# Centroid smoothing and 1x1 convolution on one core: a second PSUM tile and four load places in the first image, and row numbers copied one step ahead on GpSimd

**Profiler page.** The page is one execution under the profiler, slowest core; times in us unless marked ns, Lnnn a source line. Parts: engine busy times, 40 slices in busy tenths (PEclk is TensorE's granted clock), DMA queues, the critical chain, the costliest instruction groups (busy, mean ns, idle before and its releaser), DMA issues.

```text
span 4062.9 us, 93634 instructions
## 1 busy us (share of the span) xinstructions
PE 3889.2 (96%) x26630; PEld 3414.9 (84%) x26630; DVE 3780.7 (93%) x7226; ACT 3131.6 (77%) x7689; POOL 2519.9 (62%) x3097
## 2 busy tenths in 40 slices
PE   7789999999999999999999999999999999999967
PEld 6778888888888888888888888888888888888744
DVE  5589999999999999999999999999999999999865
ACT  3368788888888888888888888888888888888766
POOL 0066665666666576666666666576666657666676
PEclk8899999999999999999999999999999999999998
DMA  2256666666666666666666666676666666666544
GB/s 86 82 174 215 203 213 201 218 208 210 210 203 216 205 213 210 207 211 203 215 210 209 211 201 217 196 222 209 210 209 205 215 201 217 208 208 211 181 155 148
DMA packets 378262, 807.42 MB, mean 199 GB/s; under 512 B 49712, under 2 KB 50304, under 8 KB 378240
## 3 DMA queue, kind: packets, MB, share of 16 engines
q1 hardware_dynamic: 279168, 537.28, 41.6%
q0 software_dynamic: 99072, 269.88, 21.7%
HBM read 537.22 MB, written 269.75 MB: 199 GB/s over the span
## 4 chain that ended last, share of the span: by engine, by line
PE 52%; DVE 26%; issue 14%; POOL 3%; DMA 2%; DVEq 1%; ACT 1%; POOLq 0%; ACTq 0%; SPq 0%
PE conv_ps L464 12%; PE sim_ps L439 12%; PE yt_ps L430 7%; PE xt_ps L452 7%; PE conv_ps L469 6%; DVE blend L388 5%; DVE blend L345 5%; PE sum_bank L414 4%; PE sum_bank L416 4%; POOL blend L241 3%; DVE y_lo L352 3%; DVE tied L369 3%; DVE best_rank L373 3%; DVE best L367 2%; DVE rank L371 2%
## 5 line engine op out<-in xcount | busy, mean ns | idle before, releaser
L241 POOL DMA_INDIRECT blend<-centre_table,rows x2048 | 2118.9, 1035 | 894.6 <-issue 482.0
L439 PE MATMUL sim_ps<-class_t,stage 128*128 128x80 f32 x8192 | 988.7, 274 | 2.3 <-issue 1.5
L439 PEld LDWEIGHTS sim_ps<-class_t,stage 128*128 128x128 f32 x8192 | 965.6, 194 | 5.1 <-issue 4.5
L281 ACT ACTIVATE square<-blend 128x256 bf16<-128x256 f32 x2048 | 827.9, 405 | 121.5 <-DVE blend L345 93.4
L291 ACT ACTIVATE image<-xt_ps 128x1024 f32 (+1 forms) x512 | 525.8, 1027 | 459.8 <-PE xt_ps L452 459.6
L388 DVE SCALAR_TENSOR_TENSOR blend<-blend,alpha,image 128x256 f32<-128x256 f32 x2048 | 853.7, 479 | 27.3 <-ACT alpha L286 27.3
L464 PE MATMUL conv_ps<-y_hi,w_hi 128*128 128x512 f32 x2048 | 856.1, 418 | 7.6 <-ACT y_hi L276 7.5
L268 ACT ACTIVATE result<-conv_ps,bias 128x512 f32<-128x512 f32 x1024 | 648.1, 684 | 274.7 <-PE conv_ps L469 274.5
L464 PE MATMUL conv_ps<-y_hi,w_lo 128*128 128x512 f32 x2048 | 812.9, 397 | 0.0
L338 DVE TENSOR_TENSOR x_lo<-xt_ps,x_hi 128x1024 fp32r<-128x1024 f32 x512 | 623.4, 1218 | 83.0 <-ACT x_hi L295 83.0
L430 PEld LDWEIGHTS yt_ps<-ident,blend 128*128 128x128 f32 x4096 | 443.2, 141 | 303.9 <-DVE blend L388 226.7
(11 more groups left out here) (48 smaller groups left out, 3596.8 us busy)
## 6 DMA issues: line engine op xcount, KB each, us to landing
stage<-in_x_dram SPq DMA_DIRECT2D x512, 512.0 KB, 4.5
out_dram<-result SPq DMA_DIRECT2D x512, 512.0 KB
blend<-centre_table,rows POOLq DMA_INDIRECT x2048
centre_table<-centre POOLq DMA_DIRECT2D x16, 80.0 KB, 2.0
blend<-in_L_conv_fc_w_dram SPq DMA_DIRECT2D x1, 256.0 KB, 2.8
blend<-in_L_conv_centroids_dram SPq DMA_DIRECT2D x1, 80.0 KB, 1.9
bias<-in_L_conv_fc_b_dram SPq DMA_DIRECT2D x1, 1.0 KB, 2.6
```

Source lines behind the costliest of these rows:

```text
L241: pool.indirect_dma_start(blend[:, u, t, :], None, table, bass.IndirectOffsetOnAxis(rows[:, u, t:t + 1], 0)).then_inc(s_gather[u], 16)
L281: nc.scalar.activation(square[:, t], blend[:, (u + 2) % U, t], ACT.Square, accum_out=distance[:, u % 2, t:t + 1]).then_inc(s_dist, 1)
L439: last = nc.tensor.matmul(sim_ps[:, t, :], stage[:, u % 2, k, t * P:(t + 1) * P], class_t[:, k, :], start=(k == 0), stop=(k == KC - 1))
```

**Starting point.**

| what | value |
|---|---|
| time, median of 3 | 4056.44 us |
| profiled execution, its own time | 4064.73 us |
| its span in the trace | 4062.9 us |
| mean granted clock of PE | 0.987 |
| 60 to 90 us (first image): busy PE, DVE, ACT, POOL | 23.90, 14.95, 9.51, 0.00 of 30 us; clock 0.77 |
| 800 to 1200 us: the same | 395.29, 391.35, 323.38, 253.62 of 400 us; clock 1.00 |
| 3800 to 3950 us (last image): the same | 113.34, 101.76, 98.58, 102.54 of 150 us; clock 0.97 |

**Task.**

```python
sim = einsum('bchw,nc->bnhw', l2_normalize(features, axis=1), l2_normalize(centroids, axis=1))
idx = argmax(sim, axis=1)                      # class of each pixel
mask = one_hot(idx, 80, axis=1)
sum_x = einsum('bnhw,bchw->bnc', mask, features)
count = sum(mask, axis=(2, 3))[:, :, None]
cent = sum_x / maximum(count, 1.0)             # one table of 80 centres for each image
delta = einsum('bnhw,bnc->bchw', mask, cent) - features
alpha = exp(-mean(square(delta), axis=1, keepdims=True))
x = features + alpha * delta
out = relu(einsum('bchw,oc->bohw', x, fc_w[:, :, 0, 0]) + fc_b[None, :, None, None])
```

**Change tried.** Two things are changed. In the first image, where no block is yet transposed into yt_ps, odd steps put their transposes into yt_ps in place of xt_ps, and blocks are loaded into four places (the two of `stage`, and two of `blend`) in place of two; the transposes of block i then wait for x_lo of block i-2 in place of i-1. On GpSimd, each step of gathers copies the row numbers of the step after it, in one copy (two where a new image begins), and then issues its own four gathers with row numbers copied a step before.

```diff
@@ -30,6 +30,7 @@
     TOTAL = B * BLOCKS
 
 
+    ROWS = BLOCKS - 1
     GATHER = BLOCKS
     BLEND = BLOCKS + 2
     CONV = BLOCKS + 3
@@ -97,11 +98,11 @@
         s_setup_act = sem("s_setup_act")
         s_setup_dve = sem("s_setup_dve")
         s_setup_pe = sem("s_setup_pe")
-        s_load = [sem(f"s_load{n}") for n in range(2)]
+        s_load = [sem(f"s_load{n}") for n in range(U)]
         s_gather = [sem(f"s_gather{n}") for n in range(U)]
         s_store = [sem(f"s_store{n}") for n in range(2)]
         s_table = sem("s_table")
-        s_rows = [sem(f"s_rows{n}") for n in range(2)]
+        s_rows = sem("s_rows")
         s_sim = sem("s_sim")
         s_xt = sem("s_xt")
         s_best = sem("s_best")
@@ -170,12 +171,43 @@
         def nth(b, j, u):
             return b * BLOCKS + j * U + u
 
+        def alone(b, j, u):
+
+            return live(b, j, u, 0) and not live(b, j, u, CONV)
+
+        def first_image(b):
+            return isinstance(b, int) and b == 0
+
+        def stage_of(b, u):
+
+            if first_image(b) and u >= 2:
+                return blend[:, u].rearrange("p t c -> p (t c)").rearrange("p (k n) -> p k n", k=KC)
+            return stage[:, u % 2]
+
+        def xt_of(b, j, u):
+
+            if alone(b, j, u) and u % 2:
+                return yt_ps[:, :, :].rearrange("p k n -> p (k n)").rearrange("p (t c) -> p t c", t=T)
+            return xt_ps[:, :, :]
+
+        def before(b, j, u):
+
+            if u:
+                return b, j, u - 1
+            if isinstance(j, int) and j == 0:
+                return (b - 1 if isinstance(b, int) else b), GROUPS - 1, U - 1
+            return b, (j - 1 if isinstance(j, int) else j), U - 1
+
         def ring_group(b, j, ahead=0):
             return (b * GROUPS + j + ahead) % RING_GROUPS
 
         def blend_place(b, j, u):
 
             return ring_group(b, j) * U + u + 2 if u < 2 else ring_group(b, j, 1) * U + u - 2
+
+        def rows_place(b, j, u):
+
+            return ring_group(b, j, 1) * U + u + 1 if u + 1 < U else ring_group(b, j, 2) * U
 
         @block.sync
         def _(sp):
@@ -188,9 +220,13 @@
                 i = nth(b, j, u)
                 if live(b, j, u, 0):
 
-                    if behind(b, j, u, 2):
-                        sp.wait_ge(s_xt, done(i - 2))
-                    sp.dma_start(stage[:, u % 2], x_v[b, :, :, bass.ds((j * U + u) * PIX, PIX)]).then_inc(s_load[u % 2], 16)
+                    lag = U if first_image(b) else 2
+                    if behind(b, j, u, lag):
+                        sp.wait_ge(s_xt, done(i - lag))
+                    elif u >= 2:
+                        sp.wait_ge(s_const, 5)
+                        sp.wait_ge(s_setup_pe, KC)
+                    sp.dma_start(stage_of(b, u), x_v[b, :, :, bass.ds((j * U + u) * PIX, PIX)]).then_inc(s_load[u], 16)
                 if live(b, j, u, STORE):
                     n = i - STORE
                     b2, j2 = (b - 2, GROUPS - 1) if isinstance(j, int) and j == 0 else (b - 1, j - 1)
@@ -214,33 +250,49 @@
             nc.gpsimd.memset(x_hi[:, :, C:CX].bitcast(FP32), 1.0).then_inc(s_const, 1)
 
             def step(b, j, u):
-                if not live(b, j, u, GATHER):
-                    return
-                n = nth(b, j, u) - GATHER
-                fresh = isinstance(j, int) and j == 0 and u == 0
-
-                if behind(b, j, u, GATHER + U):
-                    pool.wait_ge(s_gather[u], landed(T * (b * GROUPS + j - GROUPS) - 1))
-                    pool.wait_ge(s_yt, done(n - U, KC))
-                if fresh and behind(b, j, u, GATHER + 1):
-
-                    pool.wait_ge(s_gather[U - 1], landed(T * GROUPS * (b - 1) - 1))
-                pool.wait_ge(s_index, done(n))
-                kept = index[:, bass.ds(ring_group(b, j, 1) * U + u, 1)].rearrange("p a t -> p (a t)")
-                nc.gpsimd.tensor_copy(rows[:, u, 0:T // 2], kept[:, 0:T // 2]).then_inc(s_rows[0], 1)
-                if fresh:
+                i = nth(b, j, u)
+                n = i - GATHER
+                gathers = live(b, j, u, GATHER)
+                fresh = isinstance(j, int) and j == 0 and u == 0 and gathers
+                ahead = (u + 1) % U
+                if gathers:
+                    if behind(b, j, u, GATHER + 1):
+                        pool.wait_ge(s_rows, done(n, 2))
+
+                    if behind(b, j, u, GATHER + U):
+                        pool.wait_ge(s_yt, done(n - U, KC))
+                    elif u >= 2:
+                        pool.wait_ge(s_xt, done(BLOCKS - U + u))
+                    if fresh:
+
+                        if behind(b, j, u, GATHER + 1):
+                            pool.wait_ge(s_gather[U - 1], landed(T * GROUPS * (b - 1) - 1))
+                        pool.wait_ge(s_centre, b)
+                if gathers and not behind(b, j, u, GATHER + 1):
+                    pool.wait_ge(s_index, 1)
+                    nc.gpsimd.tensor_copy(rows[:, 0, :], index[:, 0, :]).then_inc(s_rows, 2)
+                    pool.wait_ge(s_rows, 2)
+                if gathers:
+
+                    if behind(b, j, u, ROWS + U):
+                        pool.wait_ge(s_gather[ahead], landed(T * ((b * GROUPS + j) - GROUPS + (u + 1) // U) - 1))
+                    else:
+                        pool.wait_ge(s_index, done(i - ROWS))
+                    kept = index[:, bass.ds(rows_place(b, j, u), 1)].rearrange("p a t -> p (a t)")
+                    if fresh:
+                        nc.gpsimd.tensor_copy(rows[:, ahead, 0:T // 2], kept[:, 0:T // 2]).then_inc(s_rows, 1)
+                        pool.wait_ge(s_const, 5)
+                        pool.dma_start(table, centre[:, :]).then_inc(s_table, 16)
+                        pool.wait_ge(s_table, landed(b - 1))
+                        nc.gpsimd.tensor_copy(rows[:, ahead, T // 2:T], kept[:, T // 2:T]).then_inc(s_rows, 1)
+                    else:
+                        nc.gpsimd.tensor_copy(rows[:, ahead, :], kept).then_inc(s_rows, 2)
+                if gathers:
                     pool.wait_ge(s_const, 5)
-                    pool.wait_ge(s_centre, b)
-                    pool.dma_start(table, centre[:, :]).then_inc(s_table, 16)
-                    pool.wait_ge(s_table, landed(b - 1))
-                nc.gpsimd.tensor_copy(rows[:, u, T // 2:T], kept[:, T // 2:T]).then_inc(s_rows[1], 1)
-                pool.wait_ge(s_const, 5)
-                pool.wait_ge(s_rows[0], done(n))
-                pool.wait_ge(s_rows[1], done(n))
-                for t in range(T):
-                    pool.indirect_dma_start(blend[:, u, t, :], None, table,
-                                            bass.IndirectOffsetOnAxis(rows[:, u, t:t + 1], 0)
-                                            ).then_inc(s_gather[u], 16)
+                    for t in range(T):
+                        pool.indirect_dma_start(blend[:, u, t, :], None, table,
+                                                bass.IndirectOffsetOnAxis(rows[:, u, t:t + 1], 0)
+                                                ).then_inc(s_gather[u], 16)
 
             schedule(pool, step)
 
@@ -289,10 +341,10 @@
                     if behind(b, j, u, RING):
                         act.wait_ge(s_y, done(i - RING))
                     nc.scalar.activation(image[:, bass.ds(ring_group(b, j) * U + u, 1)].rearrange("p a t c -> p (a t) c"),
-                                         xt_ps[:, :, :], ACT.Copy).then_inc(s_kept, 1)
+                                         xt_of(b, j, u), ACT.Copy).then_inc(s_kept, 1)
                     if behind(b, j, u, 1):
                         act.wait_ge(s_sum, done(i - 1))
-                    nc.scalar.activation(x_hi[:, :, 0:C], xt_ps[:, :, :], ACT.Copy).then_inc(s_hi, 1)
+                    nc.scalar.activation(x_hi[:, :, 0:C], xt_of(b, j, u), ACT.Copy).then_inc(s_hi, 1)
 
             schedule(act, step)
 
@@ -335,7 +387,7 @@
                     dve.wait_ge(s_hi, done(i - 1))
                     if behind(b, j, u, 2):
                         dve.wait_ge(s_sum, done(i - 2))
-                    nc.vector.tensor_tensor(x_lo[:, :, :], xt_ps[:, :, :], x_hi[:, :, 0:C].bitcast(FP32),
+                    nc.vector.tensor_tensor(x_lo[:, :, :], xt_of(*before(b, j, u)), x_hi[:, :, 0:C].bitcast(FP32),
                                             ALU.subtract).then_inc(s_lo, 1)
                 if live(b, j, u, BLEND):
                     n = i - BLEND
@@ -376,7 +428,7 @@
                         dve.wait_ge(s_sum, done(i - 1))
                     nc.vector.tensor_tensor(mask[:, :, :], order[:, :, :], per_class(best_rank[:, :]), ALU.is_equal).then_inc(s_mask, 1)
                     if behind(b, j, u, RING):
-                        dve.wait_ge(s_rows[1], done(i - RING))
+                        dve.wait_ge(s_rows, done(i - RING, 2))
                     nc.vector.tensor_scalar(index[:, bass.ds(ring_group(b, j) * U + u, 1)].rearrange("p a t -> p (a t)"),
```

(15 more changed lines are left out.)

**Effect.** Faster: a run takes 1.1% less time than it did.

The kernel with the change takes 4009.26 us (median of 4 runs, 4008.36 to 4010.88), the kernel before 4055.38 us in the runs beside it (4053.61 to 4057.08): a ratio of 0.9887, 95% interval 0.987 to 0.9904. The change makes it faster by 1.1%, 46 us.

The account below looks back on a forecast made before the run. Each stage was given its own limit: a closed loop through PE's class sums in the first image, DVE in the middle, GpSimd in the last. 4056.4 - 18 = 4038.4 us; predicted 4039 us, range 4025 to 4055 us.

Parts of the forecast that it names:

- the first image gains nothing: First image: transposes still stand behind class sums that wait for the newer x_lo, the loop stays closed; 0 us.
- the gain lies in the last image, where GpSimd sets the pace: Last image: no block is loaded, DVE waits for gathers, GpSimd works without a pause at 6.73 us a step.
- a step there saves 0.58 us, 18 us in all: Last image, GpSimd: 1.29 us from first copy to first gather becomes 0.71 us, saving 0.58 us times 31 steps, 18 us.
- the 480 steps of the middle gain nothing: Middle: DVE is busy 97 to 98% and hardly waits for gathers, 2.5 us in 3400; earlier gathers are worth nothing.
- The way to the other side: Middle: earlier gathers write descriptors while DVE reads SBUF, 0.06 us more a step, 4067 us; slower by over 0.2%: 0.07.
- the starts of an image come out about even: At 15 image starts: half a copy more between centres and their store, one self-wait behind it goes; about even.

**Why the prediction was right or wrong.**

The main cause of the outcome is GpSimd's wait for its own copies, in the last image, with what that wait set off. With the wait put back alone, and everything else of the change kept, the kernel took 4049.36 us, 0.9976 of the kernel before (0.9966 to 0.9986), and the last image 231.0 us; the whole change is at 0.9887, with 194.4 us, and the kernel before has 234.2 us there. The second copy is a cause too: put back alone it makes the last image 211.5 us. The two overlap, since 36.6 and 17.1 us are together more than the 39.8 us that were gained.

- **That the first image gains nothing: right.** The argument was that on PE the transposes stand behind the class sums of the block before, which wait for the newer x_lo, so that a second PSUM tile and more load places change nothing. The first centres come at 216.5 us before and 216.6 us after, and with this half of the change alone the ratio is 0.9994 (0.9984 to 1.0003). A gain of over 6 to 7 us lies outside that interval, a smaller one does not.
- **That the gain lies in the last image, where GpSimd sets the pace: right.** 39.8 us came off there. GpSimd still sets the pace afterwards: with half of ACT's squares left out its step stayed at 5.40 us.
- **That a step there saves 0.58 us, 18 us in all: wrong, and the step that failed.** It saved 1.33 us. The prediction took the copies from 0.56 to about 0.4 us, and the wait of 0.78 us to the 0.31 us that lie between gathers. The copies went to 0.19 us and the wait to 0.16 us: 0.94 us a step (0.32 + 0.62). The other 0.39 us is a term that the sum put at nothing without a reason. It left the gathers as they were, though the rows showed one of four at 1.68 us and the others at 0.95. That gather was long because it began while DVE subtracted the image from the blend, 0.38 us in, and gathers that begin 0.07 to 1.1 us into that subtraction end 2.02 to 2.06 us after its start, in all 910 cases of the traces. DVE began then because it had just been waiting for gathers. The copy of 0.39 us was long in the same way, under DVE's blend. These lengths were taken for the instructions' own cost; they were an effect of the order in time. With the wait put back alone they came back, the copy at 0.40 us and the second gather at 1.79 us.
- **That the 480 steps of the middle gain nothing: wrong, by 14.2 us in the two traces, and by about 6 us if one goes by the medians (46 us less the 39.8 us of the last image, an estimate).** DVE bounds them and hardly waits for gathers, which is so. But DVE's busy time itself fell, from 3527.2 to 3514.7 us for the same instructions. In the kernel before, `rank` has a slot of 0.44 us in place of 0.36 in 130 of 480 steps, in each of which a gather begins 0.04 to 0.05 us behind it; after the change no gather begins so near and no slot is long. These slots are 10.1 us of the difference. DVE's waits for gathers in the middle fell as well, from 6.2 to 2.9 us. In the kernel with the first image's half alone 50 slots are long and the middle takes 3605.4 us; in the five traces with none it takes 3598 to 3603 us. So the size goes with the count. GpSimd's steps in the middle are the same in the kernel with 50 and in the one with 130 long slots, so the count is not set by GpSimd's code alone; whether it differs between executions of one kernel, no run shows. The link between the gathers' place and `rank` is read from the traces; no run moved that collision alone.
- **The way to the other side, that earlier gathers would cost DVE 0.06 us a step: wrong in its sign.** It had the right mechanism, a collision of gathers with DVE, and it did not ask whether the kernel before already paid for it. Where both start within about 0.05 us, one of them is held up, and the kernel before had that in 303 of its 480 steps.
- **That the starts of an image come out about even** is not settled by itself. It lies within the 14.2 us of the middle.

**What to carry to other kernels.**

An engine that copies something and then waits for its own copy pays the whole round trip in each step (0.78 us here, against 0.16 without the wait); make the copy one step ahead, so that the wait is over when it is reached. When a trace shows the same instruction with two durations in a fixed place (0.95 and 1.68 us here), look first for what the other engine does at that moment, and price a change as if the long one may vanish or move. And read the order of an engine's program before counting buffers: a second tile is worth nothing where the instruction ahead of it waits for the same thing.

**What the runs showed of the hardware.**

- **A gather on GpSimd that begins under one DVE instruction ends at a fixed time after that instruction's start.** While DVE subtracts `image` from `blend` (both in SBUF, 128x1024, 1.22 us), a gather that begins 0.07 to 1.1 us after DVE ends 2.02 to 2.06 us after DVE's start, in all 910 cases of the seven traces. So it can take twice its 0.95 us: in the last image of the kernel before it takes 1.69 us in the mean of 20, while the other 60 gathers there take 0.94 to 0.96; with the wait alone put back it is 1.79 and 0.95 us. Where it began less than 0.07 us after DVE, it took 0.95 to 0.96 us in five cases and 1.99 to 2.01 in five. Under DVE's scalar_tensor_tensor the cost is smaller, 0.95 to 1.23 us in the last image of the kernel after.
- **A copy of row numbers waits for a DVE instruction in the same way.** One that begins 0.05 to 0.3 us into one of DVE's scalar_tensor_tensor on `blend` ends 0.04 to 0.05 us after that instruction, in all 254 cases of the seven traces: 0.39 us in the kernel before. One that begins 0.01 us before that instruction's end takes 0.17 us, one with DVE idle 0.19. The Trainium skill, "SBUF — State Buffer", section "Who interferes with whom", says that a DVE instruction with two SBUF inputs contends with a GpSimd instruction that reads SBUF; the trace agrees for the copies, 0.39 against 0.19 us. The same section expects, as an inference, that descriptor generation is spared by such a tensor_tensor; for these indirect gathers, which read their row numbers from SBUF, the measured 1.69 against 0.95 us is against that.
- **When both start within 0.06 us, either can lose.** In the kernel before, DVE's `rank` took 0.40 us in place of 0.32 in the 130 steps in which a gather began 40 to 47 ns after it, and the gather 0.96; where the gather began 47 to 62 ns after it, `rank` kept its 0.32 us and the gather took 1.10 to 1.12.
- **The end of a wait is worth more than its length.** With the wait alone put back, 0.75 us stood in place of 0.16 us, and the step became 6.71 us in place of 5.43: 1.28 us for a wait that is 0.59 us longer. The gathers took 0.50 us more in sum (4.65 against 4.15) and the copy 0.20 us more (0.40 against 0.19), both held up by DVE.
